# Decoder layer on one core: the scalings ahead of two eight-bit roundings go from GpSimd to VectorE

## The diff under test

Both scalings leave GpSimd's list and stand in VectorE's, each directly ahead of its rounding, with the same operands and the same signals. The orders of the remaining stages stay. The rounding still waits for the scaling's signal, which VectorE now gives to itself.

```diff
@@ GpSimd
-            def a0(b):
-                a_max(pool, b)
-                x_here(pool, b)
-                x_round.before(pool, b)
-                o_round.before(pool, b)
-                carried(pool, "pool")
-                for t in range(T):
-                    ins = pool.tensor_scalar(y_a[:, t, :], x_in[:, t, :], st_a[:, 1, t:t + 1], 127.0, ALU.mult, ALU.mult)
-                ins.then_inc(x_scaled.sem, 1)
...
                 pool.tensor_tensor(rs_a[:, 1, :], rs_a[:, 0, :], neghalf, ALU.pow).then_inc(rms_here.sem, 1)
-                b_max(pool, b)
-                x_round(pool, b)
-                carried(pool, "pool")
-                for t in range(T):
-                    ins = pool.tensor_scalar(y_a[:, t, :], out_a[:, t, :], st_a[:, 5, t:t + 1], 127.0, ALU.mult, ALU.mult)
-                ins.then_inc(o_scaled.sem, 1)
...
-            run(pool, first, [(B, a4), (C_, b4), (A, a3), (C_, c1), (NEXT, a0), (NEXT, a1), (C_, c2)], last)
+            run(pool, first, [(B, a4), (C_, b4), (A, a3), (C_, c1), (NEXT, a1), (C_, c2)], last)
@@ VectorE
+            def a0_y(b):
+                a_max(dve, b)
+                x_round.before(dve, b)
+                o_round.before(dve, b)
+                for t in range(T):
+                    ins = dve.tensor_scalar(y_a[:, t, :], x_in[:, t, :], st_a[:, 1, t:t + 1], 127.0, ALU.mult, ALU.mult)
+                ins.then_inc(x_scaled.sem, 1)
+
+            def a3_y(b):
+                b_max(dve, b)
+                x_round(dve, b)
+                for t in range(T):
+                    ins = dve.tensor_scalar(y_a[:, t, :], out_a[:, t, :], st_a[:, 5, t:t + 1], 127.0, ALU.mult, ALU.mult)
+                ins.then_inc(o_scaled.sem, 1)
...
-                             (B, of(b2, 0, 1, 1)), (C_, c1), (A, a3_round), (C_, of(c1_top, 0)), (C_, of(c1_top, 1)), (B, of(b2, 0, 2, 0)),
+                             (B, of(b2, 0, 1, 1)), (C_, c1), (A, a3_y), (A, a3_round), (C_, of(c1_top, 0)), (C_, of(c1_top, 1)), (B, of(b2, 0, 2, 0)),
...
-                             (A, of(a3_z, 0)), (NEXT, a0_round), (A, of(a4_stats, 0)), (A, of(a3_z, 1)), (B, of(b2, 1, 0, 0)), (B, of(b2, 1, 0, 1)),
+                             (A, of(a3_z, 0)), (NEXT, a0_y), (NEXT, a0_round), (A, of(a4_stats, 0)), (A, of(a3_z, 1)), (B, of(b2, 1, 0, 0)), (B, of(b2, 1, 0, 1)),
```

More of the change, by code:

```diff
@@ L548, in c2 @@
                 pool.tensor_tensor(rs_c[:, 1, :], rs_c[:, 0, :], neghalf, ALU.pow).then_inc(rc_here.sem, 1)
-            first = [(0, a0), (0, a1), (0, a3), (1, a0), (0, a4), (1, a1), (1, a3), (2, a0), (2, a1)]
+            first = [(0, a1), (0, a3), (0, a4), (1, a1), (1, a3), (2, a1)]
             last = [(6, a4), (5, b4), (7, a3), (5, c1), (7, a4), (5, c2), (6, b4), (6, c1), (6, c2), (7, b4), (7, c1), (7, c2)]
-            run(pool, first, [(B, a4), (C_, b4), (A, a3), (C_, c1), (NEXT, a0), (NEXT, a1), (C_, c2)], last)
+            run(pool, first, [(B, a4), (C_, b4), (A, a3), (C_, c1), (NEXT, a1), (C_, c2)], last)
         @block.scalar
@@ L1471, in _ @@
             of = lambda f, *n: lambda b: f(b, *n)
-            first = [(0, a0_round), (0, a0), (0, of(a1_nat, 0, (0,))), (0, of(a1_nat, 0, (1,))), (0, of(a1_t8, 0, (0,))), (0, of(a1_nat, 0, (2,))),
+            first = [(0, a0_y), (0, a0_round), (0, a0), (0, of(a1_nat, 0, (0,))), (0, of(a1_nat, 0, (1,))), (0, of(a1_t8, 0, (0,))), (0, of(a1_nat, 0, (2,))),
                      (0, of(a1_t8, 0, (1,))), (0, of(a1_nat, 1, (0,))), (0, of(a1_nat, 1, (1,))), (0, of(a1_nat, 1, (2,))), (0, of(a1_t8, 0, (2,))),
@@ L1475, in _ @@
                      (0, of(a2_out, 0, 1)), (0, of(a2_max, 1)), (0, of(a2_out, 1, 0)), (0, of(a2_out, 1, 1)), (0, a2_rec), (0, a3_ms), (0, of(a3, 0)),
-                     (0, of(a3, 1)), (0, a3_round), (1, a0), (0, of(a3_z, 0)), (0, of(a4_stats, 0)), (1, a0_round), (0, of(a3_z, 1)),
+                     (0, of(a3, 1)), (0, a3_y), (0, a3_round), (1, a0), (0, of(a3_z, 0)), (0, of(a4_stats, 0)), (1, a0_y), (1, a0_round), (0, of(a3_z, 1)),
                      (0, of(a4_stats, 1)), (0, of(a4_stats, 2)), (0, a4), (1, of(a1_nat, 0, (0,))), (1, of(a1_nat, 0, (1,))), (1, of(a1_nat, 0, (2,))),
@@ L1482, in _ @@
                      (0, of(b2, 0, 2, 0)), (0, of(b2, 0, 2, 1)), (1, of(a2_out, 1, 1)), (1, a2_rec), (0, of(b2, 0, 3, 0)), (0, of(b2, 0, 3, 1)),
-                     (1, a3_ms), (0, of(b2_max, 0)), (1, of(a3, 0)), (1, of(a3, 1)), (0, of(b2, 1, 0, 0)), (1, a3_round), (0, of(b2, 1, 0, 1)),
-                     (0, of(b2, 1, 1, 0)), (0, of(b2, 1, 1, 1)), (1, of(a3_z, 0)), (2, a0_round), (0, of(b2, 1, 2, 0)), (1, of(a3_z, 1)),
+                     (1, a3_ms), (0, of(b2_max, 0)), (1, of(a3, 0)), (1, of(a3, 1)), (0, of(b2, 1, 0, 0)), (1, a3_y), (1, a3_round), (0, of(b2, 1, 0, 1)),
+                     (0, of(b2, 1, 1, 0)), (0, of(b2, 1, 1, 1)), (1, of(a3_z, 0)), (2, a0_y), (2, a0_round), (0, of(b2, 1, 2, 0)), (1, of(a3_z, 1)),
                      (0, of(b2, 1, 2, 1)), (0, of(b2, 1, 3, 0)), (2, of(a1_nat, 0, (0,))), (0, of(b2, 1, 3, 1)), (0, of(b2_max, 1)),
@@ L1493, in _ @@
                     (6, of(b2, 0, 0, 1)), (6, of(b2, 0, 1, 0)), (6, of(b2, 0, 1, 1)), (7, of(a3, 1)), (6, of(b2, 0, 2, 0)), (6, of(b2, 0, 2, 1)),
-                    (7, a3_round), (5, c1), (6, of(b2, 0, 3, 0)), (6, of(b2, 0, 3, 1)), (6, of(b2_max, 0)), (5, of(c1_top, 0)), (5, of(c1_top, 1)),
+                    (7, a3_y), (7, a3_round), (5, c1), (6, of(b2, 0, 3, 0)), (6, of(b2, 0, 3, 1)), (6, of(b2_max, 0)), (5, of(c1_top, 0)), (5, of(c1_top, 1)),
                     (5, of(c1_top, 2)), (6, of(b2, 1, 0, 0)), (6, of(b2, 1, 0, 1)), (7, of(a3_z, 0)), (6, of(b2, 1, 1, 0)), (6, of(b2, 1, 1, 1)),
```

## The computation

```python
def _bitlinear(x, w, b):
    w_scale = max(mean(abs(w)), 1e-5)
    w_q = sign(w / w_scale)
    x_scale = max(max(abs(x), axis=-1), 1e-5)
    x_q = round(x / x_scale * 127.0)           # scaling, then rounding
    return einsum('...i,oi->...o', x_q, w_q) * (x_scale * w_scale / 127.0) + b

qkv = _bitlinear(x, qkv_w, qkv_b)              # first use
out = softmax(q k^T over the 16 heads of a token) v + q @ kv_state
attn = _bitlinear(_rmsnorm(out, norm_w), proj_w, proj_b)   # second use
x = layernorm(x + attn)
x = layernorm(x + windowed_cross_attention(x, ctx) @ Wo)   # 32 heads, 8 key heads, fp32
x = layernorm(x + x @ base_w.T + base_b + 2 * lora_of_top2_experts(x))
```

## Baseline

| | |
|---|---|
| median of 3 runs | 990.68 us (988.96 to 991.64) |
| profiled execution, own time | 988.25 us |
| its span | 986.4 us |
| busy: TensorE, VectorE, ScalarE, GpSimd | 84%, 53%, 33%, 9% |
| granted TensorE clock, mean | 0.98 |
| chain that ended last | PE 60%, ACT 15%, DVE 14%, issue 6%, POOL 1% |
| GpSimd scalings L509 and L529 | 16 each, 704 and 692 ns on average |
| VectorE roundings L1223 and L1229 | 8 each, 793 and 783 ns on average |
| idle time of VectorE ahead of L1229 that GpSimd's L529 ended | 2.6 us in the whole span, over 2 waits |

### One profiled run, no edit

The page is one execution under the profiler, slowest core; times in us unless marked ns, Lnnn a source line. Parts: engine busy times, 40 slices in busy tenths (PEclk is TensorE's granted clock), DMA queues, the critical chain, the costliest instruction groups (busy, mean ns, idle before and its releaser), DMA issues.

```text
span 986.4 us, 22679 instructions
## 1 busy us (share of the span) xinstructions
PE 831.1 (84%) x10257; PEld 522.6 (53%) x10257; DVE 520.7 (53%) x1058; ACT 325.1 (33%) x420; POOL 85.7 (9%) x103
## 2 busy tenths in 40 slices
PE   3678687888998899889998899889987988798985
PEld 2345466346644585358644674458544754374342
DVE  4345448443874567544854387445844481425222
ACT  5142221434225321543134422532154313230420
POOL 1101101100210021000300021001100010010010
PEclk9799999999999999999999999999999999899999
DMA  8910100000002000100010000200000000000000
GB/s 317 206 51 23 43 3 1 23 23 3 1 2 65 2 2 1 44 23 2 2 44 22 3 2 1 65 2 2 1 23 23 2 1 1 22 2 1 1 22 22
DMA packets 18815, 27.08 MB, mean 27 GB/s; under 512 B 5400, under 2 KB 7576, under 8 KB 18720
## 3 DMA queue, kind: packets, MB, share of 16 engines
q1 hardware_dynamic: 18432, 24.84, 8.5%
q10 hardware_dynamic: 288, 0.80, 0.2%
HBM read 21.44 MB, written 4.19 MB: 26 GB/s over the span
## 4 chain that ended last, share of the span: by engine, by line
PE 60%; ACT 15%; DVE 14%; issue 6%; SPq 2%; DMA 2%; POOL 1%; ACTq 0%; POOLq 0%; DVEq 0%
ACT p_b L700 9%; PE ps L1040 7%; PE ps L1074 6%; PE ps L963 5%; PE ps L1113 5%; DVE max_b L1352 4%; PE ps L946 4%; PE ps L1005 4%; PE ps L981 3%; PE ps L800 2%; SPq L458 2%; PE ps L1049 2%; PE ps L873 2%; PE ps L971 1%; PE ps L852 1%
## 5 line engine op out<-in xcount | busy, mean ns | idle before, releaser
L700 ACT ACTIVATE p_b<-ps 128x2048 f32<-128x2048 f32 x64 | 106.5, 1664 | 102.3 <-PE ps L1049 102.3
L1352 DVE TENSOR_REDUCE max_b<-ps 128x4 f32<-128x768 f32 (+2 forms) x160 | 106.0, 711 | 39.3 <-PE ps L1019 34.1
L1040 PE MATMUL ps<-q_b,k_b 32*128 32x512 f32 (+1 forms) x512 | 66.7, 591 | 26.1 <-ACT p_b L700 23.5
L1005 PE MATMUL ps<-k_b,q_b 32*128 32x192 f32 (+2 forms) x1024 | 56.3, 334 | 21.2 <-DVE max_b L1352 15.7
L1378 DVE STREAM_TRANSPOSE o_nat<-ps 128x512 f32<-128x512 f32 x32 | 21.0, 695 | 96.7 <-PE ps L1065 96.7
L1074 PE MATMUL ps<-wo,o_fb 128*128 128x512 f32 x128 | 62.9, 630 | 4.0 <-DVE o_fb L1394 4.0
L1065 PE MATMUL ps<-p_b,v_b 128*32 128x256 f32 (+1 forms) x1024 | 61.7, 358 | 2.7 <-ACT p_b L700 2.0
L1113 PE MATMUL ps<-base_t,x_t 128*128 128x512 f32 x128 | 62.6, 615 | 1.3 <-DVE x L1457 0.9
L1005 PEld LDWEIGHTS ps<-k_b,q_b 32*128 32x128 f32 x1024 | 39.2, 184 | 45.8 <-DVE max_b L1352 28.4
L946 PE MATMUL ps<-c_t,wq 128*128 128x256 f32 x256 | 61.8, 386 | 1.7 <-DVE nat L1234 0.9
L1252 DVE TENSOR_REDUCE max_a<-ps 128x8 f32<-128x1024 f32 x32 | 37.7, 1220 | 48.2 <-PE ps L852 48.2
(11 more groups left out here) (184 smaller groups left out, 1437.1 us busy)
## 6 DMA issues: line engine op xcount, KB each, us to landing
x_in<-x SPq DMA_DIRECT2D x8, 512.0 KB, 4.3
p_b<-ctx SPq DMA_DIRECT2D x8, 512.0 KB, 3.6
y<-x SPq DMA_DIRECT2D x8, 512.0 KB, 3.0
p_b<-L_attn_qkv_w SPq DMA_DIRECT2D x3, 1024.0 KB, 6.7
p_b<-L_xattn_Wq SPq DMA_DIRECT2D x1, 2048.0 KB, 11.0
p_b<-L_attn_proj_w SPq DMA_DIRECT2D x1, 1024.0 KB, 5.5
p_b<-L_ffn_base_w SPq DMA_DIRECT2D x1, 1024.0 KB, 10.6
wo<-L_xattn_Wo SPq DMA_DIRECT2D x8, 128.0 KB, 9.5
```

The lines of the kernel that those rows point to most:

```text
L700: act.activation(p_b[:, j % 2, :, 0:cols], ps[:, 4:8, 0:cols], ACT.Exp, scale=DB ** -0.5).then_inc(pb_here.sem, 1)
L1005: pe.matmul(bank(4 + r)[:, (i % 2) * N:(i % 2) * N + 2 * n * S], q_b[strip[r], i, :, :].rearrange("p h q -> p (h q)"), k_b[strip[r], half, ...
L1040: pe.matmul(bank(4 + r)[:, 0:nb * P], k_b[strip[r], half, 2 * j:2 * j + 2, :, :].rearrange("p c s k -> p (c s k)"), q_b[strip[r], 2 * j:2 ...
L1352: ins = dve.tensor_reduce(max_b[:, half, 0, i:i + k, 2 * n:2 * n + 2], ps[:, 4 + 2 * n:6 + 2 * n, :].rearrange("p r (i n) -> p i r n", i=2 ...
```

## On the chip

New time over old: 1.0066, so slower.

The changed kernel takes 995.69 us (six runs, 994.29 to 997.13) against 989.49 us before (six runs, 985.02 to 991.64). The ratio is 1.0066, 95% interval 1.0043 to 1.0089: slower by 0.66%. The profiled execution took 996.54 us, its span is 994.7 us (986.4 before), and its mean granted TensorE clock is 0.971 (0.980 before); all six runs show 0.971.

The account below looks back on a forecast made before the run. TensorE was taken to bound the kernel, with the chain of waits through VectorE around the roundings. 1.6 us over eight passes, plus 0.8 at the first element, less about 1 from GpSimd waits, gave +1.4: 992 us, range 987 to 999.

Parts of the forecast that it names:

- The likeliest case named: Whole kernel: 992 us, within 0.3% of the time before, chance 0.53.
- the sum: Whole kernel: 1.6 us over eight passes, about 0.8 us at the first element, about 1 us back from GpSimd waits: +1.4 us.
- 0.8 us for a pair of scalings: VectorE ahead of each rounding: two scalings add an estimated 0.8 us a pair, somewhat more than the rounding's 0.68 us.
- 0.9 us back at the gate subtraction: VectorE's gate subtraction on 16 elements: an earlier GpSimd bias addition no longer disturbs it, giving back about 0.9 us a pass.
- 0.5 us at the later gate operation: VectorE's later gate operation, 0.63 us beside GpSimd's scaling: without that scaling it gives back 0.5 us a pass.
- +0.2 us for a pass: VectorE's line in one pass: two pairs at 0.8 us less 1.4 us given back, a net +0.2 us.
- 0.8 us for the first element: Start of the first element: nothing pays for the scalings there, which adds about 0.8 us.
- the 1.4 us of a scaling pair: GpSimd's bias addition: without the scalings it can begin about 1.4 us earlier and be over before the gate subtraction.
- The step that failed: VectorE ahead of the score maxima TensorE waits for: any gain or loss reaches the end, once in each pass.
- The way to the slower side that was named: VectorE's scaling pairs take 1.40 us, sixteen cost about 10 us more, kernel 1001 us; slower by over 0.3% had chance 0.30.

## Review

### Why the prediction held in its range and missed the main term

The likeliest case named was 992 us, no change beyond 0.3%, and the kernel came out at 995.69 us, slower by 0.66%. That lies inside the range given, 987 to 999 us, but by the width of the range: the sum was +1.4 us, the kernel lost 6.2, and no term of the sum stands for what cost most of it.

**The main cause.** The slowdown is TensorE's clock. With the scaling of the input ahead of its rounding on VectorE, TensorE waits 0.97 us ahead of the transposes of that rounding and 0.36 us behind them, where it had waited about 0 and 0.62 us; behind these waits its granted clock fell to half for 3.4 us in four of the loop's five passes, where in the trace before the change it never fell. Over 730 us in the middle of the kernel it fell ten times in place of five. With only that scaling moved the kernel took 995.41 us, with only the other moved 989.06 us. With the whole change in place and nothing altered but five idle matmuls a pass laid into those two waits, the kernel took 989.24 us, against 988.54 us for the kernel before beside it.

**The clock's price.** The time at half clock in a run is twice one minus the mean clock, times its length. Over 48 runs of the kernel before, whose clock varied from 0.973 to 0.985 by itself, the time follows it: 982.46 us at 0.985, 993.25 and 994.40 us at 0.973, and a straight line through all gives 0.434 us for each us at half clock. The changed kernel spent 57.8 us at half clock, the kernel before 43.1 us on average; 14.7 x 0.434 = 6.4 us of the 7.1 us between their means (995.7 and 988.6). One common slope through all kernels' runs (0.45 us for each us) leaves 0.6 us, plus or minus 1.1, for the change itself at equal clock, and 2.0 us, plus or minus 1.0, for the input's scaling moved alone. The Trainium skill, page "TensorE: Matmul & The Clock Gate", section "Terms", puts the penalty of throttled time at that time times one minus the granted share, 0.5 at half clock; an estimate by that page of the Trainium skill is 7.4 us for the 14.7 us. The runs show 0.43 to 0.45 for each us, somewhat less.

**The sum in VectorE's line came out, in part by luck.** The prediction set 0.8 us for a pair of scalings; with the wait for its own signal a pair put 1.05 us into the line, 0.5 us more for the two. It expected 0.9 us back at the gate subtraction that GpSimd's bias addition had held up, and 0.93 came (1.10 to 0.17 us); 0.5 us at the later gate operation, and 0.45 came (0.63 to 0.18 us). Its +0.2 us for a pass is what the two traces show, 21.94 to 22.14 us, because two things that it did not count made up for the dearer scalings: another gate operation gave back 0.17 us (0.35 to 0.18 us), and the stretch around the second output step, where VectorE had waited 0.16 us for TensorE, became 0.36 us shorter (1.61 to 1.25 us). The prediction's 0.8 us for the first element, where nothing was to pay, was too much as well: the rounding there took 1.57 us before and 0.70 after, and from the start of this work to the next instruction it was 1.49 us before and 1.64 with the scalings in it. The bias addition moved 3.9 us earlier against the gate step, not the 1.4 us of a scaling pair, because it had also waited behind GpSimd's scaling for the row maxima; it made no difference.

**The step that failed** is the one that turned this sum into time: "whatever VectorE gains or loses ahead of them goes to the end, once in each pass". It took TensorE's own work as a fixed length. The 0.5 us saved and the 0.7 us added lie in different waits of TensorE: the wait for the score maxima at the rounding of the attention's output shrank from 0.88 to 0.39 us, those around the transposes of the input's rounding grew from about 0.6 to 1.33 us together. What the gate operations gave back fell into the former alone; the prediction had counted 0.5 us of it against the latter. In the sum they nearly cancel; for the clock they did not: 57.8 us at half clock in place of 43.1. The prediction had looked at which wait VectorE's maxima end, and not at the bank: the transposes write a bank that the second output step reads first, and that step stands behind the scaling and the rounding in VectorE's list, so that what the scaling added, 0.7 us net, stood between two bursts of TensorE.

**The way to the slower side that was named** (a pair of scalings at 1.40 us, the rate of the three-operand instruction, and 1001 us) did not happen: the pair took 0.88 us. The kernel became slower by another way.

**The two filled kernels.** With the same 15 idle matmuls (their results are read by nobody) in four waits of each pass the changed kernel took 987.96 us and the kernel before 983.64 us; their means are 988.0 and 984.4. They spent 36.0 and 31.3 us at half clock: 4.7 x 0.45 = 2.1 us of the 3.7 between the means; about 1.6 us, plus or minus 1.0, remain for the change itself. That and the 0.6 us above put the direct cost at about 1 us, near the +1.4 us of the prediction's sum.

**What stays open.** For the attention's exponential TensorE waits 2.08 us in both kernels, yet the clock fell there five times after the change and twice before it, each counted in one execution. With matmuls laid into the waits around the transposes of the input's rounding four of these falls were left, so they are not simply a consequence of the other ones. With matmuls laid into the wait for the exponential alone the kernel took 989.72 us, as short as with the other filling, although three falls stayed at the input's rounding. What decides whether the clock falls at one wait in one pass and not in the next was not isolated.

### What to carry to other kernels

Where TensorE is the busiest engine, a change on another engine is judged by where it puts TensorE's waits, and not by their sum alone: read the granted clock of the stretches on both sides, and price a stretch at half clock at nearly half its length (0.43 to 0.45 here). A serial operation that is moved in front of the step that frees a bank of PSUM, TensorE's output memory, goes into TensorE's wait for that bank. Whether another place for it would have been better was not tried; a place directly behind that step would probably not have helped here, since the transposes need the rounding's result too. And an operation whose only effect is seen next to another engine (16 elements in 1.10 us) is worth finding, since it pays for moved work.

### What the runs showed of the hardware that was not expected

- The same unchanged kernel runs at mean clocks from 0.973 to 0.985, and its time follows from 982.46 to 994.40 us: 12 us, more than the change's effect. Small changes in a kernel near such waits have to be compared at equal clock as well as by medians.
- The clock fell in four of five passes behind waits of 0.97 and 0.36 us on either side of 0.61 us of transposes; before the change the waits there were about 0 and 0.62 us, and it did not fall. The Trainium skill, page "TensorE: Matmul & The Clock Gate", section "HAM oscillation — how this bites in real kernels", describes a loop whose waits cost it the clock anew in each turn. The trace agrees in the pattern, though not in every turn: the falls at 275.5, 384.7, 494.0 and 709.0 us lie at the same place of their passes. In that loop of the Trainium skill the waits, for transfers, are of some 3 to 5 us. Those measured here are shorter.
- Idle matmuls that nobody reads made the tuned kernel before faster, 983.64 us against 989.43 us (ratio 0.9961, 0.9929 to 0.9992), with a mean clock of 0.984 against 0.978.
- VectorE scales 512 fp32 elements of a partition by a per-partition factor in 0.48 us (0.88 us for a pair back to back), where GpSimd took 0.70 us, and a two-tensor operation on VectorE of the same size takes 0.69 us.
